# Spreading a block's feed-forward work over the attention of the blocks behind it, in a fused transformer layer

## What was changed

Within a step the four calls of block k-2 leave their place behind ln1_unit. x1t_unit now comes right after the step's first scores and exponentials, the two ffn_unit calls come between products with V, and ln2out_unit comes ahead of the output projection. No unit is changed, and each keeps its own waits.

```diff
                 if S < 16:
                     sc_unit(b, S, 0, 0)
                     exp_unit(b, S, 0, 0)
+                if 0 <= Q2 < 16:
+                    x1t_unit(b, Q2)
                 if 0 <= P < 16:
                     av_unit(b, P, 0)
...
                 if 0 <= P < 16:
                     av_unit(b, P, 1)
+                if 0 <= Q2 < 16:
+                    ffn_unit(b, Q2, 0)
+                if 0 <= P < 16:
                     recip_unit(b, P, 0)
...
                 if 0 <= P < 16:
                     av_unit(b, P, 2)
+                if 0 <= Q2 < 16:
+                    ffn_unit(b, Q2, 1)
                 if S < 16:
                     sc_unit(b, S, 1, 1)
                     exp_unit(b, S, 1, 1)
...
                     mask_unit(b, S, 2, 0)
+                if 0 <= Q2 < 16:
+                    ln2out_unit(b, Q2)
                 if 0 <= P < 16:
                     wo_unit(b, P, 0)
...
                     wo_unit(b, P, 1)
                     ln1_unit(b, P)
-                if 0 <= Q2 < 16:
-                    x1t_unit(b, Q2)
-                    ffn_unit(b, Q2, 0)
-                    ffn_unit(b, Q2, 1)
-                    ln2out_unit(b, Q2)
-                if 0 <= P < 16:
                     rstd1_unit(b, P)
                     x1norm_unit(b, P)
```

## The computation

```python
q = (x @ Wq + bq); k = (x @ Wk + bk); v = (x @ Wv + bv)
scores = einsum('bgrsd,bgswd->bgrsw', qg, k_win)      # window of 256 keys
probs = softmax(scores)
out = einsum('bgrsw,bgswd->bgrsd', probs, v_win)
x = layernorm(x + out @ Wo + bo)
# x_real, x_imag: the halves of x; W_real, W_imag: 512 x 512
y = concat(x_real @ W_real.T - x_imag @ W_imag.T + bias_real,
           x_real @ W_imag.T + x_imag @ W_real.T + bias_imag)
x = layernorm(x + y)
```

## The kernel as it stood

| what | value |
|---|---|
| time, median of 3 runs | 1582.7 us (1579.83 to 1590.04) |
| profiled execution, its own time | 1581.23 us |
| profiled execution, span of the slowest core | 1579.7 us |
| spans of the 8 cores | 1573.3 to 1579.7 us |
| TensorE matmul busy | 899.7 us (57%) |
| VectorE busy | 515.3 us (33%) |
| ScalarE busy | 393.9 us (25%) |
| GpSimd busy | 325.8 us (21%) |
| mean granted TensorE clock | 0.713 to 0.717 of full speed |
| chain that ended last | PE 45%, DVE 22%, issue 12%, DMA 7%, POOL 7%, ACT 5% |

### Profiler output for the unedited kernel

One profiled execution on the slowest core, in us unless ns is written; L12 is line 12 of the kernel. 1 busy time (PEld: TensorE's weight loads), 2 busy tenths in 40 slices (PEclk: granted clock), 3 DMA queues, 4 the chain that ended last, 5 costly groups with the idle time before them and its releaser, 6 DMA issues.

```text
span 1579.7 us, 17008 instructions; the slowest of 8 cores (1573.3 to 1579.7 us)
## 1 busy us (share of the span) xinstructions
PE 899.7 (57%) x4568; PEld 372.0 (24%) x4568; DVE 515.3 (33%) x1539; ACT 393.9 (25%) x673; POOL 325.8 (21%) x324
## 2 busy tenths in 40 slices
PE   0075336666566647666654676665566647566663
PEld 0032002222222213222221322222222213222221
DVE  0011453343134421434443103344134421444433
ACT  3332114222223213222310334222223213223200
POOL 0000014332023211322310014322023211223210
PEclk9987555677676667767667775777676667776667
DMA  5510000000200010000001200000200020000000
GB/s 136 167 54 1 0 1 1 14 14 14 67 1 27 14 67 1 14 14 14 27 14 47 72 15 1 14 14 14 67 1 27 14 67 1 14 15 27 14 14 27
DMA packets 15869, 44.51 MB, mean 28 GB/s; under 512 B 3091, under 2 KB 5539, under 8 KB 15782
## 3 DMA queue, kind: packets, MB, share of 16 engines
q0 software_dynamic: 9216, 33.56, 6.0%
q1 hardware_dynamic: 6566, 9.87, 2.2%
HBM read 26.65 MB, written 16.78 MB: 27 GB/s over the span
## 4 chain that ended last, share of the span: by engine, by line
PE 45%; DVE 22%; issue 12%; DMA 7%; POOL 7%; ACT 5%; DVEq 1%; SPq 0%; ACTq 0%; POOLq 0%
PE pW L764 12%; PE pW L637 10%; PE pW L411 8%; POOL EX L539 6%; DVE scr L650 5%; DMA xs<-x 4%; DVE attn L590 4%; PE pS L562 2%; PE pS L505 2%; PE pT L612 2%; PE pW L768 2%; DVE pre L680 1%; DVE pre L783 1%; DVE attnT L620 1%; DVE x1T L742 1%
## 5 line engine op out<-in xcount | busy, mean ns | idle before, releaser
L523 ACT ACTIVATE EX<-pS,expbias 128x512 bf16<-128x512 f32 x384 | 243.0, 684 | 322.5 <-PE pS L505 322.4
L505 PE MATMUL pS<-QT,KT 64*128 64x512 bf16 x384 | 146.7, 528 | 123.1 <-ACT EX L523 118.7
L539 POOL TENSOR_TENSOR EX<-EX,maskl_s 128x512 bf16<-128x512 bf16 x128 | 145.3, 1166 | 302.8 <-ACT EX L523 302.2
L539 POOL TENSOR_TENSOR EX<-EX,maskr_s 128x512 bf16<-128x512 bf16 x128 | 144.5, 1150 | 255.7 <-ACT EX L523 255.7
L637 PE MATMUL pW<-wo_sb,attnT 128*128 128x512 bf16 x512 | 163.1, 477 | 19.8 <-DVE attnT L620 19.8
L764 PE MATMUL pW<-wrt,x1T 128*128 128x512 bf16 x256 | 92.2, 498 | 116.1 <-DVE x1T L742 116.1
L796 ACT ACTIVATE st<-st 128x1 f32<-128x1 f32 x32 | 6.5, 204 | 506.0 <-DVE st L660 506.0
L411 PE MATMUL pW<-XT,wq_sb 128*128 128x512 bf16 x512 | 127.4, 415 | 8.9 <-DVE XT L391 8.9
L381 PE MATMUL pT<-identb,x_tm 128*128 128x128 bf16 x256 | 32.0, 304 | 174.7 <-ACT x_tm L371 158.5
L817 POOL DMA_DIRECT2D y<-outst x32 | 18.8, 588 | 519.6 <-DVE outst L809 286.5
L562 PE MATMUL pS<-VB,EX 128*128 128x65 bf16 x1536 | 96.5, 231 | 40.1 <-DVE attn L590 22.3
(11 more groups left out here) (81 smaller groups left out, 762.8 us busy)
## 6 DMA issues: line engine op xcount, KB each, us to landing
xs<-x POOLq DMA_DIRECT2D x32, 512.0 KB, 4.7
y<-outst POOLq DMA_DIRECT2D x32, 512.0 KB, 3.0
wstage<-wq SPq DMA_DIRECT2D x4, 512.0 KB, 4.2
xs<-wq SPq DMA_DIRECT2D x4, 512.0 KB, 4.7
wstage<-wo SPq DMA_DIRECT2D x4, 512.0 KB, 4.3
xs<-wo SPq DMA_DIRECT2D x4, 512.0 KB, 4.2
wstage<-wk SPq DMA_DIRECT2D x1, 512.0 KB, 4.9
xs<-wv SPq DMA_DIRECT2D x1, 512.0 KB, 4.9
```

The lines of the kernel that those rows point to most:

```text
L505: i = ten.matmul(pS[quad % 2][:, :], lhsT, rhs, start=True, stop=True, tile_position=(rowbase, 0)) if cur == "t" else None
L523: i = sca.activation(EX[:, exi * 512:(exi + 1) * 512], pS[quad % 2][:, :], AF.Exp, bias=expbias[:])
L539: i = gps.tensor_mul(EX[:, exi * 512:(exi + 1) * 512], EX[:, exi * 512:(exi + 1) * 512], m[:]) \
```

## Timing with the edit

Run time went down by 12.7%.

The changed kernel took 1382.7 us (median of 10 runs, 1380.15 to 1385.8) against 1582.95 us (10 runs beside it). The ratio is 0.8726, 95% interval [0.8706, 0.8746]: 12.7% faster, 200 us. The range of the prediction held it, in its lower part. In some executions the cores of one half of the chip show a lower granted clock and the time is longer; the times here are medians of all runs, the ratios compare the undisturbed ones alone.

A forecast was written before the change was run, and what follows sets the result against it. TensorE was taken to bound the 34.07 us step. Waits (4.4 + 4.1 + 0.7 - 4.9 - 0.8 = 3.5 us) plus clock (2.1 us) save 5.6 us in 28 steps, 157 us: 1425 us, range 1370 to 1495.

The forecast's parts named there:

- Removes the first two waits and adds one: TensorE's waits for the first exponentials (4.4 us) and the x1T copy (4.1 us) go; a wait for x1norm comes.
- cover the exponentials and the first normalisation, 0.7 us more: In the attention, the moved feed-forward halves hide waits for exponentials and the first normalisation, saving 0.7 us a step.
- The wait for x1norm, put at 4.9 us: At the next step's opening x1t needs x1norm, after layer-norm statistics, two ScalarE steps and normalisation; TensorE idles about 4.9 us.
- The output projection's wait for its bank: Behind ln2out's addition, the output projection waits some 0.8 us longer for its bank.
- The clock, 2.1 us a step: One long TensorE gap instead of two: 5 us less slow work, but the 2.5 us wait may cost clock; 2.1 net.
- 28 full steps: Waits and clock together save 5.6 us in each of the 28 full steps, 157 us in all.
- The way to slower: Clock never rises: TensorE busy 29.4 us plus 8.8 us waits, 38.2 us a step, about 1700 us; slower by over 1%: 0.03.

## Review

### Why the prediction was right, and where its sum was wrong

**The main cause.** The change gains because the feed-forward matmuls (ffn) run between scores and products with V, where TensorE followed ScalarE's exponentials and could not be used fully, while the second layer norm (ln2out) waits until VectorE and ScalarE have served the attention. Both halves are needed: with the four units moved to the early place but kept together the kernel took 1582.4 us, as before (1583.0); with ffn spread and ln2out right behind it 1476.3 us; with ffn together and ln2out late 1530.8 us; with both 1382.7 us. The attention matmuls that ffn is spread over (four products with V and three pairs of scores) take 3.5 us with ffn between them and 5.9 us, though mostly at the full clock, where ffn stands ahead of them in one piece.

**What the prediction claimed.** 1425 us, range 1370 to 1495: 5.6 us in each of 28 steps, 3.5 us of it from waits and 2.1 us from the clock. The direction was right, and so was the gain of an ordinary step, one without a projection of Q, K and V: the mean fell from 32.9 to 27.3 us, 5.6 us. The way there was right only in part, and that the two figures agree to the tenth is luck: in the step read TensorE's idle time fell by 3.0 us, its busy time by 3.8.

- *"Removes the first two waits and adds one."* True of the trace: 4.4 and 4.1 us went, 6.2 us came. But the early place alone does not do it. The kernel with the same units early but together traded the 4.1 us wait for one of 5.0 us for the normalised rows (x1norm) and gains nothing, because ScalarE again works off the second layer norm ahead of exponentials (3.7 us). The wait for the exponentials went only where ln2out left that place. With ln2out late, TensorE waits 2.5 us for the normalised attention, as before; with ln2out right behind the second, spread ffn half it waited 6.6 us.
- *The ffn halves "cover the exponentials and the first normalisation, 0.7 us more".* This is the term that was mis-sized. Only 0.7 us was listed as a wait. But before, three products with V and three pairs of scores ran from 651.5 to 657.9 us, 6.4 us, and from 652 to 658 us TensorE counted as busy for 4.8 us of the 6, at the half clock. With idle matmuls (nobody reads their result) put into TensorE's waits, the granted clock was 0.94 in the step, and that stretch still took 5.8 us: a pair of exponentials, 1.27 us, comes every 1.9 us, and TensorE follows. The half clock hid a wait. Before, this stretch and ffn's 7.1 us (673.3 to 680.4) stood one behind the other, 13.5 us; after, 8.5 us hold both, with a fourth product with V in them as well. Of the 5.0 us less, 2.1 lie in ffn (7.1 to 5.0 us), more of which ran at the full clock, and 2.9 in the attention (6.4 to 3.5 us).
- *The wait for x1norm, put at 4.9 us.* It was 6.2. The sum of squares of the first layer norm (L650) took 2.42 us and not 1.23, because GpSimd's last masks, held back by the store, ran beside it. With the store alone moved behind the masks L650 took 1.23 us and the wait 5.0 us. The output projection's wait for its bank grew by 0.5 us (0.6 to 1.1) and not by 0.8. The Trainium skill, page "SBUF — State Buffer", section "Who interferes with whom", says that a VectorE instruction with two SBUF inputs contends with a GpSimd instruction that reads SBUF. This case's trace agrees: L650 reads pre twice, and it ended 1.1 us after the masks had (611.45 against 610.37 us).
- *The clock, 2.1 us a step.* In the step read, TensorE's busy time fell by 3.8 us. Held up by idle matmuls alone, the clock is worth at least 3.8 us an ordinary step to the kernel before (32.9 to 29.1, 1489.5 us in all) and 0.6 us to the changed one (27.3 to 26.7, 1371.5 us). The two gains overlap and can't be added: 2.4 us of the 5.6 remain when the clock is held in both kernels.
- *"28 full steps", each alike.* Four of these gain 12.8 us and not 5.6. Before, the store and so the loads of x behind it on GpSimd's queue waited for ln2out at the end of the step: the first load was issued at 575.5 us, 16.2 us after the output projection had ended (559.3). After, it was issued 2.2 us behind it (521.55 against 519.3), and the first product with Wq came 17.3 us behind instead of 32.8. In the three kernels with other orders of these units the intervals with a projection were 66.7 to 70.0 us, against 76.7 before and 63.9 in the changed kernel. No run isolates the loads from the ffn time (some 6 us) that left the same stretch. These four steps (29 us more than forecast), the seam between the sequences (138.7 to 128.6 us) and the end (11 us), less 8 us lost at the start of the sequences, are why 1382.7 lies below the 1425.
- *The way to slower, that a broken-up order keeps the clock low.* It did not come. The clock rose in the first ffn half in the step read, and the mean granted clock of the step went from 0.70 to 0.75.

What ends the ordinary step now is the way from the copy of attnT to the next x1t, 14.3 us, through the output projection and both layer norms on VectorE. Holding the clock with idle matmuls left it at 14.1 us, in part because the sum of squares then took 3.2 us beside the masks.

### What to carry to other kernels

A unit that waits for nothing but its operands belongs between units that wait for another engine on each other's account, as scores and exponentials do here; a list of waits does not show that room where TensorE runs at half its clock, since slow matmuls fill it. Place the tail of the moved work (here a layer norm) by what its engines owe to others: the same spread with the tail right behind it, ahead of the attention's normalisation, lost half of the gain (1476.3 against 1382.7 us). After such a move look again for operations of VectorE and GpSimd that now run side by side, and for loads queued behind a store.

### What the runs showed that was not expected

- A shorter wait hardly shortened the step. With the wait for x1norm cut from 6.2 to 5.0 us by the later store, the clock came back 5.7 us instead of 4.2 us after the work resumed, and the ordinary step went from 27.3 to 27.0 us only. Why the clock came back later is not shown.
- The clock also fell with little idleness: in the changed kernel with idle matmuls TensorE was busy until 608.3 us, idle until 610.05, busy again, and the granted clock was 0.95 in the window from 611 us and 0.50 in the next.

```profile
610.00:611.00 1.00, 0.90 (x18) 1.00 0.00 0
611.00:612.00 1.00, 0.72 (x11) 0.95 0.00 0
612.00:613.00 1.00, 1.00 (x13) 0.50 0.00 0
```

Why it fell there and not in the wait itself is left open.
